# One run of 14 chunks of 128 inner rows, gated by a selection product, for the experts of a perceiver's second layer

## The chip, the cores and the metric

The kernel runs on one core of a Trainium2 chip. The metric is the device time of one execution, in microseconds, as the median of several runs. The engines are TensorE (PE; its weight loads PEld), VectorE (DVE), ScalarE (ACT), GpSimd (POOL) and SyncE (SP, which here issues transfers). Granted clock 1.00 means 2.4 GHz on TensorE, 0.50 means 1.2 GHz.

## The reference

Two layers, each a cross-attention of 4 x 128 latents to 4 x 2048 context rows (16 heads of 8), a self-attention and a mixture of experts, all with residuals. What is changed is the mixture of layer 1, with 8 routed experts of 176 inner rows, of which each token takes 2, and a shared one of 2 x 176 rows:

```python
logits = xf @ gate_w.T
scores = jax.nn.softmax(logits, axis=-1)
topw, topi = jax.lax.top_k(scores, 2)
topw = topw / (topw.sum(axis=-1, keepdims=True) + 1e-20)
wdense = zeros((T, 8)).at[arange(T)[:, None], topi].set(topw)
hg = jnp.einsum('th,ehi->eti', xf, wg)
hu = jnp.einsum('th,ehi->eti', xf, wu)
eo = jnp.einsum('eti,eih->eth', jax.nn.silu(hg) * hu, wd)
y = jnp.einsum('te,eth->th', wdense, eo)
shared = jax.nn.silu(xf @ swg) * (xf @ swu) @ swd
x = x + (y + shared)
```

## The kernel before

All work is one list of items, `PLAN`, and each engine walks it in order and does its part of each item. The list is written out by hand: `OPENING`, the steps of layer 0 with what stands after each (`AFTER`; `N` is the next chunk of the running maxima), `MIDDLE`, the steps of layer 1, and `ENDING`. So an engine's queue is the order of the list, and an item that waits on an engine holds all later items on that engine.

`ENDING` begins when the last cross-attention is summed. It holds the self-attention of batches 2 and 3 (`xturn` to `aout`, with `amax`, `aneg`, `ashift`, `attend`, `apv`, `aturn`, `aback`) and the layer 1 experts, in two groups of two batches (256 tokens each). Group 0 stands between the attention's items; group 1 comes after the last norm (`stats`, `apply`, `turn ('f', 1, 1)`) and the routing (`route 1 1`).

The 8 experts and the two halves of the shared one make 10 units of 176 rows, each cut in 2 chunks of 88. For a chunk `up1` does two float32 products (gate half into a tile of the ring `scores`, up half into one of the ring `tiles`: three PSUM banks pT0, pT1 and pX, used in turn by nearly everything else); ScalarE takes the silu of the first (`gate1`, L1493), VectorE multiplies (`hidden1`, L1867) and signals after its own end. `down1` (L1257) sums an expert's two chunks for two batches in a tile of `tiles`, and `weigh` (L1839, L1842) adds that times the token's gate to `acc`. `finish_ffn` (L1855) adds `acc` to x, and SyncE stores it (L2090). `routes` (L1793 to L1830) is a chain of small VectorE steps behind the route product (L1194), with one ScalarE exp in it; the norm's turn is L974, the copy of it L1349. The turn of an attention output is L1129, the normalising of the last cross-attention L1759. The up and down weights are loaded by SyncE at L2085 and L2086.

The layer 0 experts have the same form with 128-row chunks (`up0`, L1213) and stand here for comparison; so do the score products of the cross-attention (L1086, bf16, 128 x 128 weights, 256 columns) and the key split's difference (L1662).

Of the kernel before, what the change touches and what calls it, by code (L numbers as in the profile page):

```python
# [24 lines left out]
NT = B * T  # L25
# [20 lines left out]
U1 = E1 + 2  # L46
QSCALE = DK ** -0.5
# [5 lines left out]
ORDER1 = [E1, E1 + 1] + list(range(E1))  # L53
# [8 lines left out]
NFIRST = CONST["swap"][0]  # L62

# [56 lines left out]
def max_steps():  # L120
# [27 lines left out]
    ('score', 0, 0, 0, 1): [N, N, ('key', 1, 0), N, N],  # L148
    ('score', 0, 0, 1, 1): [N, ('split', 1, 0), ('key', 1, 1), ('split', 1, 1)],
    ('score', 0, 0, 2, 0): [N],  # L150
    ('score', 0, 0, 3, 0): [N],
    ('score', 0, 0, 3, 1): [N],
    ('pv', 0, 0, 1): [N],
    ('score', 0, 0, 4, 1): [N, ('key', 1, 2)],
    ('score', 0, 0, 5, 0): [N, ('split', 1, 2)],
    ('pv', 0, 0, 2): [('key', 1, 3), N],
# [65 lines left out]
    ('pv', 1, 0, 3): [('split', 2, 2), ('key', 2, 3), ('split', 2, 3)],  # L222
    ('score', 1, 0, 6, 0): [N, N],
# [83 lines left out]
    ('score', 2, 1, 0, 0): [N],  # L307
    ('score', 2, 1, 0, 1): [N, ('aq', 0)],
# [41 lines left out]
    ('score', 3, 0, 3, 0): [N],  # L350
    ('score', 3, 0, 3, 1): [('xturn', 2), ('stk', 0, 2), N],
# [41 lines left out]
    ('score', 3, 1, 13, 1): [('fill', 'ka3', 0)],  # L393
    ('pv', 3, 1, 10): [('turn', ('f', 0, 0)), ('stq', 1, 5)],
# [18 lines left out]
    ('pv', 4, 0, 5): [('turn', ('x', 2))],
# [14 lines left out]
    ('score', 4, 0, 14, 0): [N],  # L428
# [55 lines left out]
    ('pv', 5, 0, 5): [('mload', 5)],  # L484
# [116 lines left out]
    ('pv', 6, 1, 11): [('stq', 3, 7)],  # L601
# [4 lines left out]
    ('pv', 6, 1, 13): [('val', 7, 2), ('val', 7, 3)],  # L606
    ('score', 7, 0, 0, 0): [('fill', 'ka', 1), N],
# [194 lines left out]
def kst_no(n, half):  # L802
    return (2 * n + half + 2 * (n // B)) % 4
# [1365 lines left out]
```

## Time and profile before

| | us |
|---|---|
| median of 3 runs | 788.79 (788.47 to 793.91) |
| the profiled execution | 790.6 |
| its span, first to last instruction | 788.8 |
| TensorE busy, VectorE busy, ScalarE busy | 739.8, 590.3, 448.1 |

The time of an execution is a little longer than its span. Durations below come from the profiled execution, in microseconds from the start of its span. A busy TensorE is counted with pipelined matmuls, so back-to-back matmuls are read from their starts or from the chain that ended last, not from their own durations.

### The profile page before, as it was taken

Reading aid. Unit: us, or ns where it says so; the run is one execution under the profiler, and the core shown is the slowest. Engines: PE = TensorE matmul, PEld = TensorE weight load, DVE = VectorE, ACT = ScalarE, POOL = GpSimd, SP = SyncE. Lnnn points to the kernel's source line nnn. Section 1 sums busy time; section 2 is a strip of 40 time slices with the busy share of each in tenths; the row PEclk is TensorE's granted clock in tenths of the full one; section 3 lists DMA queues with packets and bytes.
Section 4 is the critical chain, followed back from the end, with each engine's and each line's share of the span. In section 5 each row is a group of like instructions: output and inputs, shape, how many; then the busy total and the mean of one; then the engine's idle time right before and its main releaser. Section 6 shows DMA issues by size and latency. Waiting matters only on the chain.

```text
span 788.8 us, 20465 instructions
## 1 busy us (share of the span) xinstructions
PE 739.8 (94%) x8219; PEld 479.0 (61%) x8219; DVE 590.3 (75%) x1475; ACT 448.1 (57%) x633; POOL 106.1 (13%) x116
## 2 busy tenths in 40 slices
PE   7989999999999999986989999999999999988888
PEld 3235665755576866664764566556656666755566
DVE  7988888888989555545688976887799777466655
ACT  4337676675675775655534555655655656745332
POOL 3611011021100013206003000300121000110000
PEclk9989999999999999998998999999999999999979
DMA  7643504504551000361006400262055210000000
GB/s 264 137 85 56 94 16 69 95 2 81 83 213 42 2 11 3 63 124 48 1 10 102 105 2 2 52 122 45 1 104 86 96 45 2 2 1 1 2 7 8
DMA packets 17088, 45.05 MB, mean 57 GB/s; under 512 B 6923, under 2 KB 7819, under 8 KB 16139
## 3 DMA queue, kind: packets, MB, share of 16 engines
q1 hardware_dynamic: 14979, 35.59, 22.8%
q0 software_dynamic: 1152, 4.19, 1.8%
q10 hardware_dynamic: 864, 3.96, 1.3%
q8 instruction: 66, 1.08, 0.6%
q14 instruction: 27, 0.22, 0.1%
HBM read 18.30 MB, written 0.26 MB: 24 GB/s over the span
## 4 chain that ended last, share of the span: by engine, by line
PE 74%; DVE 15%; issue 4%; ACT 2%; DMA 2%; POOL 1%; SPq 1%; DVEq 0%; ACTq 0%; POOLq 0%
PE pO L1097 13%; PE pS L1086 12%; PE pT L1030 7%; PE pS L1082 7%; PE pX L1030 4%; PE pT L1229 3%; PE pS L1213 3%; DVE mx L1684 3%; PE pT L1018 3%; DVE mx L1699 2%; PE pT L991 2%; PE pS L1246 2%; PE pT L1060 2%; PE pS L991 1%; PE pX L991 1%
## 5 line engine op out<-in xcount | busy, mean ns | idle before, releaser
L1395 ACT ACTIVATE p_sb<-pS 128x1024 f32<-128x1024 f32 x136 | 137.3, 1024 | 99.3 <-PE pS L1086 97.4
L1086 PE MATMUL pS<-qst,big 128*128 128x256 bf16 x1024 | 191.3, 274 | 0.1
L1086 PEld LDWEIGHTS pS<-qst,big 128*128 128x128 bf16 x1024 | 96.3, 98 | 87.7 <-issue 19.9
L1686 DVE CUSTOM_DVE_ANT_0 pT<-pT,mbf 128x512 f32<-128x512 f32 x167 | 115.1, 706 | 26.2 <-PE pT L1030 24.5
L1030 PE MATMUL pT<-big,qst 96*128 96x512 bf16 x320 | 123.4, 388 | 4.5 <-DVE qst L1713 1.4
L1684 DVE TENSOR_REDUCE mx<-pT 128x1 f32<-128x512 f32 x153 | 100.6, 684 | 14.5 <-PE pT L1030 13.4
L1082 PE MATMUL pS<-identb,mbf 128*128 128x512 bf16 x256 | 98.7, 386 | 0.1
L1395 ACT ACTIVATE ctx_sb<-pS 128x1024 f32<-128x1024 f32 x64 | 65.4, 1025 | 45.1 <-PE pS L1086 45.0
L1395 ACT ACTIVATE mbf<-pS 128x1024 f32<-128x1024 f32 x64 | 64.0, 1024 | 27.3 <-PE pS L1086 27.0
L1686 DVE CUSTOM_DVE_ANT_0 pX<-pX,mbf 128x512 f32<-128x512 f32 x89 | 62.9, 707 | 17.6 <-PE pX L1030 16.9
L1097 PE MATMUL pO<-p_sb,v_sb 128*9 128x128 f32 x2048 | 69.4, 273 | 0.0
L1030 PE MATMUL pX<-big,qst 96*128 96x512 bf16 x160 | 62.2, 389 | 2.2 <-DVE mx L1684 0.7
L1097 PEld LDWEIGHTS pO<-p_sb,v_sb 128*9 128x9 f32 x2048 | 50.0, 90 | 17.4 <-issue 15.5
L1684 DVE TENSOR_REDUCE mx<-pX 128x1 f32<-128x512 f32 x71 | 48.5, 684 | 5.6 <-PE pX L1030 4.6
L1970 POOL TENSOR_TENSOR kf<-kf,kp 128x512 f32<-128x512 f32 x14 | 16.5, 1182 | 237.3 <-ACT kf L1368 237.1
L1213 PE MATMUL pS<-xnt,big 128*128 128x256 f32 x144 | 41.1, 392 | 2.2 <-ACT p_sb L1395 1.4
L1030 PEld LDWEIGHTS pT<-big,qst 96*128 96x128 bf16 x320 | 31.2, 98 | 19.0 <-DVE mx L1684 4.0
L1493 ACT ACTIVATE ctx_sb<-pS 88x256 f32<-88x256 f32 x40 | 15.1, 381 | 40.9 <-PE pS L1246 36.7
L1686 DVE DVE_READ_ACCUMULATOR2_ANT mx<- 128x1 f32 x256 | 35.9, 140 | 0.2
L1082 PEld LDWEIGHTS pS<-identb,mbf 128*128 128x128 bf16 x256 | 25.3, 99 | 16.3 <-issue 12.9
L1097 PE MATMUL pO<-mbf,v_sb 128*9 128x128 f32 x1024 | 35.1, 273 | 0.0
L1097 PE MATMUL pO<-ctx_sb,v_sb 128*9 128x128 f32 x1024 | 34.9, 273 | 0.0
(279 smaller groups left out, 1207.2 us busy)
## 6 DMA issues: line engine op xcount, KB each, us to landing
big<-kp SPq DMA_DIRECT2D x384, 64.0 KB, 2.4
mraw<-in_mask POOLq DMA_DIRECT2D x8, 512.0 KB, 5.3
ctx_sb<-in_ctxt ACTq DMA_DIRECT2D x3, 1024.0 KB, 7.0
big<-in_w1t SPq DMA_DIRECT2D x1, 2304.0 KB
big<-in_w2t SPq DMA_DIRECT2D x1, 2304.0 KB
big<-in_wgu SPq DMA_DIRECT2D x1, 1760.0 KB
ctx_sb<-in_ctxt SPq DMA_DIRECT2D x4, 256.0 KB, 5.9
big<-in_wd SPq DMA_DIRECT2D x1, 880.0 KB
```

The costliest lines, as they stand in the source:

```text
L991: mm_(tile[:, cols], w, rhs, start=True, stop=True).then_inc(ready, 1)
L1018: ins = mm_(tile[:, i * 128:(i + 1) * 128], ctx_sb[:, a:a + 128], wx("wv"), start=True, stop=True)
L1030: mm_(tile[:, :], qst[0:SHIFT, b, p, h % 2, :], kst[kst_no(n, half)][0:SHIFT, pair, kc * 512:(kc + 1) * 512], start=True, stop=True).then_ ...
L1082: mm_(o, mb[:, n % 2, k], identb[:, None, :].to_broadcast([128, 4, 128]), start=True, stop=False, skip_group_check=True)
L1086: ins = mm_(o[:, i * 256:(i + 1) * 256], kst[kst_no(n, half)][:, p, k], qst[:, b, half * PU + p, :, :], start=(layer == 0), stop=True, ski ...
L1097: ins = mm_(out[32 * j:32 * j + VW, (g0 + g) * 128:(g0 + g + 1) * 128], vt[:, 4 * (g0 + g) + j, :], p[:, i, (4 * g + j) * 128:(4 * g + j + ...
L1213: mm_(tile[:, 0:256], w1_sb[:, ORDER0[i], k * 128:(k + 1) * 128], xnt[:, columns(FG[0][g])], start=True, stop=True)\
L1229: ins = mm_(tile[:, j * 128:(j + 1) * 128], hid0[g][i % 2][:, k, j * T:(j + 1) * T], w2_sb[:, ORDER0[i] * C0 + k, :], start=(j == 0 and k ...
L1395: nc.scalar.activation(p[:, i, :], tile[:, :], ACT.Exp).then_inc(free, 1)
L1684: v.tensor_reduce(mx[:, h, kc:kc + 1], tile[:, :], AX.X, ALU.max).then_inc(free, 1)
L1686: v.tensor_tensor_reduce(tile[:, :], tile[:, :], mb[:, n % 2, kc * 512:(kc + 1) * 512], 1.0, -3e38, ALU.add, ALU.max, mx[:, h, kc:kc + 1]) ...
L1970: order.step(g.tensor_tensor(f, f, kp[:, 0, ks], ALU.subtract))
```

## The change

The 1760 inner rows of the layer 1 units are taken as one run and cut into 14 chunks of 128 (the last has 96). 11 chunks hold routed rows and may cross from one expert to the next; 3 are the shared expert's (the eleventh to the fourteenth position, taken first). The gate no longer goes on the expert's output but on the inner rows: routing also splits the gates into three bf16 parts (four VectorE steps), TensorE turns them (`gt1`), ScalarE copies them, and a bf16 product with a 0/1 selection matrix (`gb`, two chunks per tile) spreads each gate over its expert's rows; VectorE multiplies the hidden rows by it (`gate_hidden`), two chunks at once. All down products of a group sum in one half of the bank `pO`, and `finish_ffn` reads it there; `acc` and `weigh` are gone for this layer. The first down of group 1 waits for the final add of group 0, as its first matmul starts the bank anew. Hidden rows have eight slots. The down weights are loaded in 32 pieces, since a chunk's rows come from several places; the selection matrix is loaded from the constants. `ENDING` is ordered anew, and some sixty entries of `AFTER`, `OPENING` and `MIDDLE` move by a few places.

```diff
+NH1 = U1 * F1
+NC1 = -(-NH1 // 128)
+GATED = E1 * F1 // 128
+OPEN1 = NC1 - GATED
+HSLOTS = 8
-ORDER1 = [E1, E1 + 1] + list(range(E1))
+ORDER1 = [*range(GATED, NC1), *range(GATED)]
...
-    ('score', 4, 0, 0, 0): [N, N],
-    ('score', 4, 0, 0, 1): [N],
-    ('score', 4, 0, 1, 0): [N],
-    ('score', 4, 0, 1, 1): [N],
+    ('score', 4, 0, 0, 1): [N, N],
+    ('score', 4, 0, 1, 1): [N, N, N],
...
 ENDING = [
-    ('xturn', 7), ('up1', 0, 0, 0), ('up1', 0, 0, 1), ('xback', 7), ('xout', 7), ('stats', ('a', 5)), ('amax', 1, 2, 0), ('up1', 0, 1, 0),
...
-    ('up1', 0, 7, 1), ('down1', 0, 6), ('ashift', 1, 3), ('up1', 0, 8, 0), ('up1', 0, 8, 1), ('attend', 1, 3, 0), ('attend', 1, 3, 1),
-    ('aout', 1, 2), ('down1', 0, 7), ('up1', 0, 9, 0), ('up1', 0, 9, 1), ('apv', 1, 3), ('aturn', 1, 3), ('aback', 1, 3), ('aout', 1, 3),
-    ('stats', ('f', 1, 1)), ('apply', ('f', 1, 1)), ('down1', 0, 8), ('down1', 0, 9), ('turn', ('f', 1, 1)), ('fin', 1, 0), ('up1', 1, 0, 0),
-    ('route', 1, 1), ('up1', 1, 0, 1), ('up1', 1, 1, 0), ('up1', 1, 1, 1), ('down1', 1, 1), ('up1', 1, 2, 0), ('up1', 1, 2, 1), ('up1', 1, 3, 0),
...
+    ('xturn', 7), ('up1', 0, 0), ('xback', 7), ('xout', 7), ('stats', ('a', 5)), ('up1', 0, 1), ('amax', 1, 2, 0), ('apply', ('a', 5)),
+    ('down1', 0, 0), ('down1', 0, 1), ('up1', 0, 2), ('turn', ('a', 5)), ('amax', 1, 2, 1), ('gt1', 0), ('aq', 5), ('ak', 5), ('swapq', 5),
+    ('av', 5), ('down1', 0, 2), ('up1', 0, 3), ('up1', 0, 4), ('gb', 0, 0), ('amax', 1, 2, 2), ('amax', 1, 2, 3), ('up1', 0, 5), ('down1', 0, 3),
+    ('swapk', 5), ('down1', 0, 4), ('stq', 5, 0), ('stq', 5, 1), ('aneg', 1, 2), ('up1', 0, 6), ('up1', 0, 7), ('ashift', 1, 2), ('up1', 0, 8),
+    ('gb', 0, 1), ('attend', 1, 2, 0), ('stq', 5, 2), ('stq', 5, 3), ('stq', 5, 4), ('attend', 1, 2, 1), ('up1', 0, 9), ('down1', 0, 5),
+    ('down1', 0, 6), ('apv', 1, 2), ('gb', 0, 2), ('aturn', 1, 2), ('stq', 5, 5), ('down1', 0, 7), ('stq', 5, 6), ('stq', 5, 7), ('up1', 0, 10),
+    ('stk', 5, 0), ('gb', 0, 3), ('up1', 0, 11), ('amax', 1, 3, 0), ('amax', 1, 3, 1), ('amax', 1, 3, 2), ('amax', 1, 3, 3), ('aneg', 1, 3),
+    ('aback', 1, 2), ('up1', 0, 12), ('down1', 0, 8), ('down1', 0, 9), ('ashift', 1, 3), ('gb', 0, 4), ('up1', 0, 13), ('attend', 1, 3, 0),
+    ('attend', 1, 3, 1), ('gb', 0, 5), ('down1', 0, 10), ('down1', 0, 11), ('aout', 1, 2), ('apv', 1, 3), ('down1', 0, 12), ('down1', 0, 13),
+    ('aturn', 1, 3), ('aback', 1, 3), ('aout', 1, 3), ('stats', ('f', 1, 1)), ('apply', ('f', 1, 1)), ('turn', ('f', 1, 1)), ('route', 1, 1),
+    ('up1', 1, 0), ('up1', 1, 1), ('up1', 1, 2), ('fin', 1, 0), ('up1', 1, 3), ('down1', 1, 0), ('gt1', 1), ('down1', 1, 1), ('down1', 1, 2),
+    ('up1', 1, 4), ('up1', 1, 5), ('up1', 1, 6), ('gb', 1, 0), ('gb', 1, 1), ('up1', 1, 7), ('up1', 1, 8), ('up1', 1, 9), ('down1', 1, 3),
+    ('gb', 1, 2), ('down1', 1, 4), ('up1', 1, 10), ('up1', 1, 11), ('up1', 1, 12), ('up1', 1, 13), ('down1', 1, 5), ('down1', 1, 6), ('gb', 1, 3),
+    ('gb', 1, 4), ('gb', 1, 5), ('down1', 1, 7), ('down1', 1, 8), ('down1', 1, 9), ('down1', 1, 10), ('down1', 1, 11), ('down1', 1, 12),
+    ('down1', 1, 13), ('fin', 1, 1),
 ]
...
+            def up1(g, s):
...
+                a, n = ORDER1[s] * 128, width1(s)
                 for w in range(2):
+                    tile, ready, free = (scores, tiles)[w].claim(("up1", g, s, w))
                     pe.wait_ge(*free)
+                    mm_(tile[0:n, 0:256], wgu_sb[:, w, a:a + n], xnt[:, columns(FG[1][g])], start=True, stop=True).then_inc(ready, 1)
+
+            def turn_parts(g):
+
+                tile, ready, free = tiles.claim(("gt1", g))
                 pe.wait_ge(*free)
+                pe.wait_ge(gparts_ready, g + 1)
+                for j, b in enumerate(FG[1][g]):
+                    ins = nc.tensor.transpose(tile[:, :].bitcast(BF16)[0:3 * E1, j * T:(j + 1) * T],
+                                              gparts[:, b, :, :].rearrange("p i e -> p (i e)"), identb[:, :])
                 ins.then_inc(ready, 1)
+
+            def spread(g, m):
...
+                tile, ready, free = tiles.claim(("gb", g, m))
+                pe.wait_ge(*free)
+                for i, c in enumerate(range(2 * m, min(2 * m + 2, GATED))):
+                    ins = mm_(tile[:, i * 256:(i + 1) * 256], select[:, c, :], gt1[:, columns(FG[1][g])], start=True, stop=True)
+                ins.then_inc(ready, 1)
+
+            def down1(g, s):
+
+                if s < OPEN1:
+                    pe.wait_ge(h_ready, g * NC1 + s + 1)
+                else:
+                    pe.wait_ge(gated_ready, g * ((GATED + 1) // 2) + (s - OPEN1) // 2 + 1)
...
+                if g == 1 and s == 0:
+                    pe.wait_ge(x_done, 1)
+                n = width1(s)
+                for j in range(2):
+                    a = (2 * g + j) * 128
+                    ins = mm_(pO[:, a:a + 128], hid1[0:n, slot1(s), j * T:(j + 1) * T], wd_sb[0:n, ORDER1[s], :],
+                              start=(s == 0 and j == 0), stop=(s == NC1 - 1), skip_group_check=True)
+                ins.then_inc(down_done, 1)
...
+                if layer:
...
+                    do(v.tensor_copy(gparts[:, bs, 0, :], gates[:, bs, 0:8]))
+                    link()
+                    each(10, gates[:, bs, 0:8], gparts[:, bs, 0, :], ALU.subtract)
+                    do(v.tensor_copy(gparts[:, bs, 1, :], rt[:, 10, bs, :]))
+                    link()
+                    v.tensor_tensor(gparts[:, bs, 2, :], rt[:, 10, bs, :], gparts[:, bs, 1, :], ALU.subtract).then_inc(gparts_ready, 1)
...
+                    dve.wait_ge(down_done, NC1 * (g + 1))
+                    new = pO[:, 2 * g * 128:(2 * g + 2) * 128].rearrange("p (b d) -> p b d", b=2)
+                    v.tensor_tensor(x_sb[:, bs, :], new, x_sb[:, bs, :], ALU.add).then_inc(x_done, 1)
...
+            def gate_hidden(g, m):
+
+                tile, full, free = tiles.full(("gb", g, m))
+                dve.wait_ge(*full)
+                a, n = slot1(OPEN1 + 2 * m), min(2, GATED - 2 * m)
+                h = hid1[:, a:a + n, :]
+                do(v.tensor_tensor(h, h, tile[:, 0:n * 256].rearrange("p (i t) -> p i t", i=n), ALU.mult))
+                link()
+                dve.sem_inc(gated_ready, 1)
                 dve.sem_inc(free, 1)
...
-            sp.dma_start(wd_sb[:, :, :], wd).then_inc(ld_ffn, 16)
+            for c, a, k, r, n in PIECES:
+                sp.dma_start(wd_sb[a:a + n, c, :], wd[r:r + n, k, :]).then_inc(ld_wd, 16)
+            sp.wait_ge(*value_ring(2 * B - 1).emptied(("val", 2 * B - 1, KC - 1)))
+            sp.dma_start(ctx_sb[0:3 * E1, 3 * S2:3 * S2 + NSEL], const[0:3 * E1, NCONST:NCONST + NSEL]).then_inc(ld_select, 16)
```

## Rows read from the trace of the kernel before

**Rows 1.** The page, busy time by engine: us, share of the span, instructions.
```profile
PE 739.8 (94%) x8219; PEld 479.0 (61%) x8219; DVE 590.3 (75%) x1475; ACT 448.1 (57%) x633; POOL 106.1 (13%) x116
```

**Rows 2.** Windows: length, PE, PEld, DVE, ACT, POOL busy, then clock, DMA share, GB/s.
```profile
600.00:695.00 95.00, 94.86 (x1323) 62.88 (x1321) 66.33 (x196) 59.29 (x77) 2.93 (x7) 1.00 0.15 40
695.00:744.00 49.00, 42.49 (x346) 28.84 (x335) 33.49 (x94) 22.08 (x42) 2.19 (x6) 1.00 0.00 1
744.00:762.45 18.45, 12.30 (x54) 9.23 (x46) 10.47 (x45) 5.27 (x9) 0.70 (x1) 0.72 0.02 8
762.45:786.70 24.25, 23.03 (x144) 19.26 (x144) 12.40 (x34) 6.09 (x16) 0.00 (x0) 1.00 0.00 1
```

**Rows 3.** The chain that ended last, from 690: start, us on it, what.
```profile
690.48 0.22 PE pS L1086 x2
...
764.50 0.43 PE pS L1246 x2
...
767.95 0.89 PE pT L1257 x8
```

**Rows 4.** Timeline from 740: start, us, instruction, [idle before, and what ended it].
```profile
744.99 0.63 PE L1129 MATMUL pT<-cst,o_sb 128*128 128x128 f32 x4 [0.80 <-ACT o_sb L1418]
...
748.25 3.62 PE L1257 MATMUL pT<-big,ctx_sb 88*128 88x128 f32 x16
...
751.66 0.63 PE L974 MATMUL pX<-cst,xn 128*128 128x128 f32 x2
...
754.61 0.86 PE L1194 MATMUL pT<-sm_sb,xnt 128*128 128x8 f32 x4
...
760.21 0.17 DVE L1830 TENSOR_TENSOR gates<-kf,r1c 128x16 f32<-128x16 f32 x1
...
761.91 0.42 DVE L1867 TENSOR_TENSOR ctx_sb<-ctx_sb,pT 88x256 f32<-88x256 f32 x1 [0.31 <-DVE ctx_sb L1867]
...
762.45 2.05 PE L1257 MATMUL pX<-big,ctx_sb 88*128 88x128 f32 x16 [3.07 <-DVEq L1869]
```

**Rows 5.** The chain that ended last, from 355, a layer 0 up product.
```profile
383.66 0.87 PE pS L1213 x4
```

**Rows 6.** Weight loads of L1213 and of L1246: min/median/max ns, first and last start.
```profile
L1213 PEld LDWEIGHTS pS<-xnt,big x144: 186/190/246, 289.8 to 408.0; 128*128 128x128 f32 x144
...
L1246 PEld LDWEIGHTS pS<-xnt,big x80: 152/157/270, 696.4 to 782.7; 128*88 128x88 f32 x80
```

**Rows 7.** VectorE's groups by shape, whole span: count | busy us, mean ns | idle before.
```profile
L1842 DVE SCALAR_TENSOR_TENSOR mbf<-pT,gates,mbf 128x128 f32<-128x128 f32 x48 | 14.6, 346 | 11.8 <-PE pT L1229 7.2 <-PE pT L1257 3.7 <-DVE ctx_sb L1867 0.5
...
L1662 DVE TENSOR_TENSOR kf<-kf,kp 128x512 f32<-128x512 f32 x10 | 6.9, 688 | 0.3 <-ACT kf L1368 0.2
...
L1789 DVE TENSOR_TENSOR kf<-kf 128x16 f32<-128x16 f32 x6 | 1.0, 174 | 0.2
```

**Rows 8.** Timeline from 690, VectorE right after the last routing step of group 0.
```profile
697.01 0.26 DVE L1759 RECIPROCAL rden<-pT 128x16 f32<-128x16 f32 x1
```

**Rows 9.** Windows of L1246, then L1257 (PE, PEld), then L1867 (DVE) alone.
```profile
695.00:744.00 49.00, 20.56 (x80) 11.22 (x80) 1.00 0.00 1
...
695.00:744.00 49.00, 8.42 (x64) 7.85 (x64) 1.00 0.00 1
...
695.00:744.00 49.00, 7.97 (x20) 1.00 0.00 1
```

**Rows 10.** Timeline of SyncE's transfers from 560: start, us, issue.
```profile
625.21 1.87 SPq L2086 DMA_DIRECT2D big<-in_wd  x1
```

**Rows 11.** Windows of 1 us around two falls of the clock; columns as in rows 2.
```profile
366.00:367.00 1.00, 0.13 (x1) 0.12 (x2) 0.83 (x5) 0.00 (x0) 0.13 (x1) 0.50 0.00 0
...
372.00:373.00 1.00, 1.00 (x12) 0.56 (x12) 0.33 (x1) 0.11 (x1) 0.94 (x1) 0.92 0.00 0
...
747.00:748.00 1.00, 0.53 (x2) 0.36 (x3) 0.29 (x1) 0.00 (x0) 0.00 (x0) 0.81 0.00 0
...
757.00:758.00 1.00, 1.00 (x4) 0.62 (x3) 0.83 (x6) 0.93 (x2) 0.00 (x0) 0.56 0.00 0
```

More of the change, by code:

```diff
@@ L62 @@
 NFIRST = CONST["swap"][0]
+NSEL = GATED * 64
 ATT = {}
@@ L221 @@
     ('score', 1, 0, 5, 1): [N],
-    ('pv', 1, 0, 3): [('split', 2, 2), ('key', 2, 3), ('split', 2, 3)],
-    ('score', 1, 0, 6, 0): [N, N],
+    ('pv', 1, 0, 3): [('split', 2, 2), ('key', 2, 3), N, N, ('split', 2, 3)],
     ('score', 1, 0, 6, 1): [('xback', 0)],
@@ L611 @@
     ('pv', 6, 1, 14): [('stk', 3, 0)],
-    ('pv', 6, 1, 15): [('take', 6)],
-    ('score', 7, 0, 2, 0): [N],
+    ('score', 7, 0, 2, 0): [N, ('take', 6)],
     ('score', 7, 0, 2, 1): [N],
@@ L799, with width1, slot1, pieces @@
         _users[home(key)] = key
+def width1(s):
+    c = ORDER1[s]
+    return min(128, NH1 - c * 128)
+def slot1(s):
+    return (s + HSLOTS - OPEN1) % HSLOTS
+def pieces():
+    edges = sorted({*range(0, NH1, 128), *range(0, NH1, CW1), NH1})
+    return [(lo // 128, lo % 128, lo // CW1, lo % CW1, hi - lo) for lo, hi in zip(edges, edges[1:])]
+PIECES = pieces()
+PREVIOUS1, _users = {}, {}
+for _n in range(2 * NC1):
+    PREVIOUS1[divmod(_n, NC1)] = _users.get(slot1(_n % NC1))
+    _users[slot1(_n % NC1)] = _n
 def kst_no(n, half):
@@ new lines, in down1 @@
+            def down1(g, s):
[3 more added lines that the diff above has]
+                    pe.wait_ge(gated_ready, g * ((GATED + 1) // 2) + (s - OPEN1) // 2 + 1)
+                if g == 0 and s == 0:
+                    pe.wait_ge(ld_wd, 16 * len(PIECES))
+                    pe.wait_ge(o_taken, TAKEN["take", 2 * B - 1] + 1)
+                if g == 1 and s == 0:
[6 more added lines that the diff above has]
+                ins.then_inc(down_done, 1)
@@ L1337, in _ @@
                     up1(*at)
+                elif kind == "gt1":
+                    turn_parts(*at)
+                elif kind == "gb":
+                    spread(*at)
                 elif kind == "down1":
@@ L1536, in _ @@
                     gelu(*at)
+                elif kind == "gt1":
+                    take_parts(*at)
                 elif kind == "up1":
@@ L1945, in _ @@
                     hidden1(*at)
[L1946 to L1947 removed]
+                elif kind == "gb":
+                    gate_hidden(*at)
                 elif kind == "fin":
@@ L2117, in constants @@
     out["own16"] = r[:, None] % H == np.arange(H)[None, :]
-    return np.concatenate([np.asarray(out[k], np.float32) for k in CONST], axis=1)
+    expert = np.arange(GATED * 128)[::2] // F1
+    pair = np.array([0x3F803F80], np.uint32).view(np.float32)[0]
+    select = np.zeros((128, NSEL), np.float32)
+    for e in range(E1):
+        select[[e, E1 + e, 2 * E1 + e]] = np.where(expert == e, pair, np.float32(0))
+    return np.concatenate([*(np.asarray(out[k], np.float32) for k in CONST), select], axis=1)
 def attention_weights(wq, wk, wv, wo, bq, bk, bv, bo):
```

196 lines of the change are left out of this document (87 added, 109 removed), and 7 rows, old and new, of tables (ENDING, MIDDLE).

## The prediction

> **What bounds the kernel now.** I read first the busy shares: TensorE is busy 94% of the span [rows 1]. Then the stretches, as an average says nothing of the end: in the 95 us before the ending TensorE is busy 94.86 at full clock, so there nothing is to be had except by taking matmuls away, and the change takes none there. The ending, where the changed experts run, has three stretches [rows 2]. From 695 to 744, call it A, the first group's experts (batches 0 and 1) run between the self-attention of batches 2 and 3; TensorE is busy 42.5 of 49, VectorE 33.5. From 744 to 762.45, B, the last attention output, the norm, the routing and the first two experts of the second group pass one after the other; TensorE has 12.3 of 18.45, much of it at the low clock. From 762.45 to the end of the last add, C, the other experts of the second group run alone: TensorE 23.0 of 24.25, VectorE half idle.
>
> Third, the chain that ended last, for C: it is TensorE from start to end, in a fixed beat. A chunk's up product (gate and up halves, four instructions since float32 takes two each) takes two pieces of 0.43, an expert's down product (eight instructions) 0.89; so an expert takes 4 x 0.43 + 0.89 = 2.62 and eight of them 21 us [rows 3]. Fourth, the timeline of B: it is latency. The norm's turn stands behind sixteen down matmuls, the routing product behind four up matmuls; then come the routing's small VectorE steps, and only then the hidden rows for which the first down product has waited 3.07 us [rows 4].
>
> **The change, part by part.**
>
> *Chunks of 128 in place of 88.* 1760 inner rows become 14 chunks in place of 20. A matmul's time here goes by the columns streamed, and these stay: 256 for up, 128 for down. Layer 0's up product, with 128 weight columns and 256 streamed, runs four instructions in 0.87 [rows 5], 0.217 each, as the 88-column one of layer 1 does; a down instruction takes a beat of 0.89 / 8 = 0.111, and more contraction rows add no column. So a chunk costs 0.866 + 4 x 0.111 = 1.31 us as before, and per group TensorE sheds 6 x 1.31 = 7.9 us.
>
> The load of the weights does grow, 157 to 190 ns [rows 6]. It hides as long as it is shorter than the instruction's beat, 0.215. The Trainium skill, "TensorE: Matmul & The Clock Gate", section on LDWEIGHTS, says that the load goes by the columns and not by the contraction rows; the rows agree, 33 ns for 40 columns. By that rule the new up products come close to being bound by their loads, which speaks against the change: a rival below.
>
> *The selection product.* Per group 11 bf16 matmuls of 256 columns spread the gates over the inner rows. The nearest row, bf16 128x128 with 256 columns, gives 0.11 each [rows 3], so 1.2 us, and two small turns (gt1) some 0.15. Net of these TensorE sheds 7.9 - 1.35 = 6.5 us per group.
>
> *VectorE.* Before, a hidden-row product takes 0.42, and 0.31 in which it waits for its own end before it signals: 0.73 [rows 4]. The weighing takes 0.35 for each of two batches per expert [rows 7]; I count 0.66 a pair where they follow each other. After, 14 products of 128x256, still 0.73 since time goes by the 256 columns, then 5 gate products of 512 columns and one of 256. A 128x512 product takes 0.69 [rows 7], so with the wait 1.0, and 0.73 for the short one. Per group: before 20 x 0.73 + 0.7 + 8 x 0.66 = 20.6, after 14 x 0.73 + 5 x 1.0 + 0.73 = 15.95. Added in each routing: four small steps that split the gates into three bf16 parts, at 0.175 and a gap of 0.03 [rows 7], 0.85 us. They stand in the routing itself, and what is queued behind them on VectorE waits: in A the normalising of the last cross-attention, which today starts with no idle time before it [rows 8], so A starts 0.85 late; in B the hidden rows.
>
> *A.* In it TensorE does 80 up instructions (20 chunks) and 64 down (eight experts) [rows 9]: 80 x 0.216 + 64 x 0.111 = 24.4 us. After: 56 up and 56 down instructions, 18.3, and 1.35 for gates: 19.7. That is 4.8 less (all 14 downs now fall in A; before, the last two experts' fell in B). VectorE in A: 20 products [rows 9], one copy and six weighings, 14.6 + 4.6 = 19.2 before, 15.95 + 0.85 = 16.8 after, 2.4 less. A is neither's alone, and the attention's steps have waits of their own; the ends are -4.8 (TensorE sets it) and +0.9 (latency sets it, and the four steps are added). Going through the new list item by item with these durations, the last attention output's turn comes at 742.0 where it was 745.0 [rows 4], near VectorE's figure. I take -3.0. One pair of ScalarE table loads goes (no silu falls between the last exps and that batch's copy any more); TensorE had up products to do meanwhile, so nothing for that.
>
> *B*, counted from that turn in the old time. All of the first group's downs now come ahead of it, so the norm's turn no longer queues: -0.35. The routing is put ahead of the up products: its matmuls end 1.8 earlier in all, at 753.7 in place of 755.47. The VectorE chain of 4.9 and the added 0.85 end at 759.5 [rows 4]. Then three hidden products and, new, the first group's final add (fin, 0.42 and a wait), since the first down of group 1 may only start when pO has been read: 2.7 us, 762.2 against 762.45. By then four chunks are up in both orders (at the low clock they take 2.2 each). B gives -0.25; with its ends, -1.8 if fin and the four steps cost nothing, +1 if all of it runs at the low clock.
>
> *C.* Left for TensorE: 14 downs of 0.446 = 6.2, ten chunks up, 8.66, gates 1.35: 16.25. VectorE has 11 products and the gates, 8.0 + 5.7 = 13.8, under it. At the end the last three gate products stand in a row behind the last hidden product, while TensorE still does seven downs; the last down and the add come about 0.9 after TensorE's stream would end. So 17.1, from 762.2 to 779.3, against 24.2 to 786.7 [rows 2]: -7.1. Ends: -8 if TensorE never waits, -3 if it waits a gate product at each of four places (a rival).
>
> *Loads.* The down weights come in 32 pieces in place of one, and the selection matrix in one, all from SyncE's queue after 625. Behind them stands only the output of 753. If each piece kept the queue as long as the whole matrix does now, 1.87 [rows 10], they would be out by 685, before A. Cost nothing; without that cover the first down would wait.
>
> *The order elsewhere.* Some sixty entries in the hand-written order of layers 0 and 1 move by a few places (maxima, masks, key splits). Per engine most keep their order, and where TensorE is full [rows 2] a moved entry can only make a hole. I take 0, within -2 and +2.
>
> **Sum**: -3.0 - 0.25 - 7.1 = -10.4. The profiled execution took 790.6 (span 788.8), so 780.2; the median of the runs is 1.8 under it, so **778.4**.
>
> **Rivals.**
> 1. *The ending's first part is latency.* For it: VectorE and TensorE both idle in A [rows 2], and the routing's four steps sit on the path. Against: at most steps of A the next item stands behind another in a queue. A gives +0.9 in place of -3.0: 782.3.
> 2. *The three PSUM tiles couple TensorE to VectorE in C.* Up halves, gates and gt1 share them, so TensorE can be three tiles ahead at most; each gate product keeps its tile for 1.0. For it: VectorE's 13.8 is close to 16.25. Against: ups come in threes with downs between. Four waits of 1.0: 782.4.
> 3. *The clock* (this ends slower). It fell to 0.50 (1.2 GHz) within 747 to 748, when TensorE had had little but one output's turns since 745 [rows 4], and rose within 757 to 758, some 10 us after it was busy again at 748; elsewhere work came back within 366 to 367 and the clock rose within 372 to 373, 5 us after [rows 11]. The change takes the sixteen downs out of just that stretch and leaves TensorE nearly idle from the turn to the routing. If the rise came only after C, C's 16.25 of work would take twice as long: 778.4 + 16.3 = 794.7. It decides from 10.4 us of C's work at half clock on. Against: from 752.4 there are the routing and four chunks of up products nearly without a gap, and 5 to 10 us from there is before C or at its start. The Trainium skill, "TensorE: Matmul & The Clock Gate", section "Why this matters for your kernels", says likewise that gaps between matmuls bring the half clock back; the fall at 747 agrees.
> 4. *The weight loads show.* 190 against a beat of 215 leaves 25 ns. If instead the 33 ns were added to each of the 112 up instructions: +3.7, 782.1. Against: layer 0's product has that size and the same beat [rows 5].
> 5. *The order elsewhere gains* 2 to 4: about 775.
>
> **How the numbers follow.** Forecast 0.62, rivals in order 0.13, 0.08, 0.08, 0.03, 0.06. About 1% (7.9 us) is what a measurement tells from no change; 780.9 and 796.7 are the bounds. Of the forecast's cases 0.58 lie under 780.9, and rival 5's 0.06: faster 0.64. Rival 3 with a loss in the order on top passes 796.7 with 0.04; the rest, 0.32, is within 1%. The forecast alone spans 774 to 783. With the bounds of A, C and the order the range goes from 772.5 to 786, leaving out most of rival 3.
>
> **What would show it.** Ups of about 0.86 per chunk and downs of 0.45 in a tight beat; the routing product right behind the norm's turn; in C about 17 us from the first down to the final add, TensorE busy 16 of them; the last attention's turn some 3 us sooner after 695. Wrong it would be if TensorE waited for the gate products again and again in C, if the granted clock were still 0.50 when the first down of group 1 starts, if A were as long as now, or if the stretch up to 695 had changed by over 2 us.

## The result, and the profile after

On the same chip the changed kernel takes 780.51 us (median of four, 779.03 to 781.19) where the kernel before takes 791.35 (788.47 to 794.73): the ratio is 0.9865 with a 95% interval from 0.9833 to 0.9897, 10.8 us or 1.35% faster. A second set of runs gave 0.9864 (0.9839 to 0.9888). The profiled execution took 779.03 us, its span 777.2 against 788.8. (The shared expert's chunks are the twelfth to the fourteenth of the run, not from the eleventh on, as the section on the change has it.)

The page: TensorE's busy time falls by 13.9 us, VectorE's by 7.0 (answers to [rows 1]).

```profile
PE 725.9 (93%) x8149; PEld 469.4 (60%) x8149; DVE 583.3 (75%) x1449; ACT 442.5 (57%) x621; POOL 106.5 (14%) x116
```

The same three stretches in both kernels, each from its own marks: A from the last cross-attention's turn to the last attention output's turn, B from there to the first down product of group 1, C to the end of the final add. Columns as in [rows 2]; first the kernel before.

```profile
696.05:744.99 48.94, 42.44 (x335) 28.84 (x336) 32.95 (x89) 21.95 (x42) 1.99 (x5) 1.00 0.00 1
744.99:762.45 17.46, 12.11 (x46) 9.21 (x46) 10.12 (x44) 4.68 (x8) 0.70 (x1) 0.71 0.03 8
762.45:786.66 24.21, 23.03 (x144) 19.26 (x144) 12.40 (x34) 6.09 (x16) 0.00 (x0) 1.00 0.00 1
```

The changed kernel:

```profile
600.00:695.70 95.70, 94.76 (x1321) 62.70 (x1320) 66.96 (x200) 59.83 (x79) 3.13 (x8) 1.00 0.15 39
695.70:740.48 44.78, 39.01 (x317) 27.47 (x318) 30.85 (x80) 19.29 (x36) 2.02 (x5) 1.00 0.00 1
740.48:756.98 16.50, 8.72 (x31) 6.13 (x30) 9.36 (x44) 3.40 (x7) 0.70 (x1) 0.79 0.00 0
756.98:775.06 18.08, 17.62 (x109) 14.89 (x109) 8.68 (x18) 4.20 (x11) 0.00 (x0) 1.00 0.03 9
```

So the span's 11.6 us come from A (-4.2), B (-1.0) and C (-6.1); up to A's start it is 0.3. What A and C lose is close to what TensorE sheds in them (3.4 and 5.4); the 0.7 or so beyond it in each is idle time of TensorE that went.

Timeline of B, changed kernel (answers to [rows 4]): the turn; the norm's turn, which now waits for its own data; the routing product; the last gates step and the first of the four split steps; the third hidden product; the first group's final add; the first down product, for which TensorE has been idle for 1.43, until that add has ended.

```profile
740.48 0.60 PE L1147 MATMUL pT<-cst,o_sb 128*128 128x128 f32 x4
746.39 0.66 PE L992 MATMUL pT<-cst,xn 128*128 128x128 f32 x2 [2.71 <-DVE xn L1623]
747.60 0.99 PE L1212 MATMUL pT<-sm_sb,xnt 128*128 128x8 f32 x4 [0.55 <-issue]
753.28 0.17 DVE L1886 TENSOR_TENSOR gates<-kf,r1c 128x16 f32<-128x16 f32 x1
753.49 0.17 DVE L1891 CAST ctx_sb<-gates 128x16 bf16<-128x16 f32 x1
755.75 0.42 DVE L1932 TENSOR_TENSOR ctx_sb<-ctx_sb,pT 96x256 f32<-96x256 f32 x1 [0.34 <-ACT ctx_sb L1547]
756.41 0.42 DVE L1922 TENSOR_TENSOR x_sb<-pO,x_sb 128x256 f32<-128x256 f32 x1 [0.24 <-DVE ctx_sb L1932]
756.98 0.68 PE L1301 MATMUL pO<-big,ctx_sb 128*128 128x128 f32 x4 [1.43 <-DVE x_sb L1922]
```

The chain that ended last, in C (answers to [rows 3]): TensorE without a break. An up half takes 0.43 with 128 weight columns as it did with 88, a down product 0.44. The gate products (L1284) are the odd ones: 0.32 for the first pair, and the float32 product behind them 0.2 more than its beat.

```profile
761.12 0.43 PE pT L1264 x2
761.56 0.32 PE pT L1284 x2
761.88 0.22 PE pX L1284 x2
762.09 0.63 PE pS L1264 x2
...
764.88 0.44 PE pO L1301 x4
765.33 0.32 PE pT L1284 x2
765.65 0.64 PE pO L1301 x4
...
771.28 3.33 PE pO L1301 x28
774.64 0.42 DVE x_sb L1922
```

The clock, in windows of 1 us (answers to [rows 11]): at half in B, rising within 752 to 753, before C.

```profile
746.00:747.00 1.00, 0.61 (x2) 0.36 (x2) 0.50 (x2) 0.00 (x0) 0.00 (x0) 0.50 0.00 0
...
752.00:753.00 1.00, 1.00 (x5) 0.80 (x4) 0.83 (x6) 0.00 (x0) 0.00 (x0) 0.86 0.00 0
...
757.00:758.00 1.00, 1.00 (x7) 0.77 (x8) 0.16 (x1) 0.09 (x1) 0.00 (x0) 1.00 0.25 85
```

SyncE's issues after 600 (answer to [rows 10]): the 32 pieces are out by 641, long before A.

```profile
624.88 16.07 SPq L2163 DMA_DIRECT2D big<-in_wd  x32
```

### The profile page after: what moved, and what is told of

It reads as the page before. It is cut to its first block, busy times and chain, and to the rows that moved or that the text cites. A ratio compares the mean times of both kernels' runs of the same rounds, so it can differ in the third digit from the quotient of the medians.

```text
span 777.2 us, 20269 instructions
## 1 busy us (share of the span) xinstructions
PE 725.9 (93%) x8149; PEld 469.4 (60%) x8149; DVE 583.3 (75%) x1449; ACT 442.5 (57%) x621; POOL 106.5 (14%) x116
## 4 chain that ended last, share of the span: by engine, by line
PE 74%; DVE 16%; issue 3%; ACT 2%; DMA 2%; SPq 1%; POOL 1%; DVEq 0%; ACTq 0%; POOLq 0%
PE pO L1115 14%; PE pS L1104 12%; PE pT L1048 8%; PE pS L1100 7%; PE pX L1048 4%; PE pT L1247 4%; PE pS L1231 3%; DVE mx L1740 3%; PE pT L1036 2%; DVE mx L1755 2%; PE pT L1009 2%; PE pO L1301 2%; DVE qst L1769 2%; PE pT L1078 1%; SPq L2131 1%
## 5 line engine op out<-in xcount | busy, mean ns | idle before, releaser
L1048 PE MATMUL pT<-big,qst 96*128 96x512 bf16 x318 | 120.8, 386 | 4.9 <-DVE qst L1769 1.8
L1442 ACT ACTIVATE mbf<-pS 128x1024 f32<-128x1024 f32 x64 | 64.0, 1024 | 27.6 <-PE pS L1104 27.4
L1048 PEld LDWEIGHTS pT<-big,qst 96*128 96x128 bf16 x318 | 30.9, 97 | 20.5 <-issue 3.8
L2037 POOL TENSOR_TENSOR rstd<-ve,mhalf 128x2 f32<-128x2 f32 (+2 forms) x13 | 9.3, 717 | 182.1 <-DVE ve L1615 182.1
```

Of the source, the lines that this page charges most:

```text
L1048: mm_(tile[:, :], qst[0:SHIFT, b, p, h % 2, :], kst[kst_no(n, half)][0:SHIFT, pair, kc * 512:(kc + 1) * 512], start=True, stop=True).then_ ...
L1442: nc.scalar.activation(p[:, i, :], tile[:, :], ACT.Exp).then_inc(free, 1)
```

## Experiments

The theory under test: the gain is TensorE's time per chunk, 1.31 us, times six chunks a group, less the price of the gating. Rivals: the order, VectorE (which lost the weighing), the three PSUM tiles. All results in one table; A, B, C in us from each one's profile, ratios against the kernel before on the same chip with 95% intervals. A star marks a stretch in which the granted clock was at half for 3 to 7 us, apart from the usual fall in B; more on that below.

| kernel | median us | ratio | A | B | C |
|---|---|---|---|---|---|
| before | 789.76 to 791.35 | 1 | 48.94 | 17.46 | 24.21 |
| changed | 780.51 | 0.9865 (0.9833, 0.9897) | 44.77 | 16.50 | 18.08 |
| 1 chunks of 88 | 801.71 | 1.0147 (1.0111, 1.0184) | 54.81 | 16.51 | 30.90* |
| 2 no gates | 772.23 | 0.9778 (0.9750, 0.9806) | 41.11 | 15.78 | 15.58 |
| 3 old lists | 780.30 | 0.9888 (0.9850, 0.9927) | 44.78 | 16.51 | 18.08 |
| 4 before, new order | 789.60 | 0.9992 (0.9973, 1.0010) | 49.98 | 15.98 | 24.21 |
| 5 gates apart | 781.08 (one run) | | 44.71 | 16.52 | 20.52* |
| 6 early add | 777.37 (one run) | | 44.78 | 14.92 | 18.01 |
| 7 split later | 782.36 (one run) | | 45.61* | 16.50 | 19.77* |
| 8 warm products | 780.30 (one run) | | 44.71 | 15.94 | 21.07* |
| 9 changed, again | 780.07 | 0.9864 (0.9839, 0.9888) | 44.69 | 16.51 | 18.08 |
| 10 early add, timed | 778.70 | 0.9847 (0.9827, 0.9868) | 46.37* | 14.92 | 18.01 |
| 11 downs between ups | 777.68 | 0.9831 (0.9805, 0.9857) | 46.52* | 14.19 | 18.02 |
| 12 the same, warm | 781.47 | 0.9872 (0.9849, 0.9895) | 46.55* | 15.60 | 18.00 |

Where nothing touched a stretch, and no star stands, it came out the same within 0.1 us, so a single profile tells a stretch's change far better than the medians do.

**1. The same, in chunks of 88.** The ending was written out anew for 20 chunks and 8 gate products.

```diff
-NC1 = -(-NH1 // 128)
-GATED = E1 * F1 // 128
+NC1 = -(-NH1 // CW1)
+GATED = E1 * F1 // CW1
...
-                a, n = ORDER1[s] * 128, width1(s)
+                a, n = ORDER1[s] * CW1, width1(s)
...
```

> The changed kernel with everything of the change kept (one run of inner rows, selection product, one bank for the sum, all downs of the first group ahead of the last attention) except the size: 20 chunks of 88 rows, so 8 gate products per group in place of 6. If the gain is TensorE's time per chunk (1.31 us each, no matter how many rows), group 1 has 6 chunks and 5 selection matmuls more in the last stretch: 6 x 1.31 + 5 x 0.11 = +8.4, so it takes about 26.5 us in place of 18.1, and the first group's part 3 to 8 us more: 792 to 797 in all, at or above the kernel before. If the gain comes from the order and from the weighing that VectorE lost, not from the size: within 2 us of 780.5.

Slower than the kernel before by 1.5%, where the rival said 780.5, and slower than the 792 to 797 expected. Rows: A, C and two windows of 1 us.

```profile
695.97:750.78 54.81, 47.67 (x369) 32.68 (x370) 34.90 (x88) 21.12 (x42) 2.02 (x5) 1.00 0.01 1
...
767.29:798.19 30.90, 30.44 (x162) 22.91 (x162) 12.75 (x26) 6.43 (x17) 0.00 (x0) 0.89 0.02 5
...
768.00:769.00 1.00, 1.00 (x6) 0.80 (x6) 0.00 (x0) 0.36 (x1) 0.00 (x0) 0.50 0.39 131
...
775.00:776.00 1.00, 1.00 (x6) 0.45 (x5) 0.51 (x2) 0.38 (x1) 0.00 (x0) 1.00 0.00 0
```

In A TensorE is busy 8.7 us more (47.67 against 39.01; 8.4 by the count), VectorE 4.1 (34.90 against 30.85), and A is 10.0 longer, beyond the 3 to 8 expected: A goes with TensorE. C overshoots: 30.9 against 26.5. There the clock fell a second time, from about 767.7 to 774.6; at full clock those 6.9 us are half, so C would be 27.4 by this estimate. The 0.9 that is left is near what the gate products explain: C visits the bf16 products eight times here and four times in the changed kernel, at 0.3 each by experiment 5. The size of the chunk carries the gain.

**2. The gates left out.** The list loses every `gt1` and `gb`, the routing its split.

```diff
-                if s < OPEN1:
-                    pe.wait_ge(h_ready, g * NC1 + s + 1)
-                else:
-                    pe.wait_ge(gated_ready, g * ((GATED + 1) // 2) + (s - OPEN1) // 2 + 1)
+                pe.wait_ge(h_ready, g * NC1 + s + 1)
...
```

> The changed kernel with the gating of the experts left out (no split of the gates, no selection product, no product of the hidden rows with the gates; every expert is added ungated). If TensorE sets the last stretch, it sheds the selection's time alone: 1.35 us by the count of the prediction, about 2.7 if the waits of 0.2 to 0.3 that stand at each of five passages between the bf16 and the float32 products are the price of the passage. The stretch before it, from the last attention output's turn to the first down product, loses the four split steps, 0.85. The first group's part loses between 0.8 and 2.4. In all 775 to 778. If VectorE's gate products hold TensorE back through the three PSUM tiles, the last stretch loses 4 us or more: 774 or less.

```profile
695.72:736.83 41.11, 36.01 (x303) 26.77 (x304) 26.33 (x70) 18.77 (x35) 2.02 (x5) 1.00 0.00 1
736.83:752.61 15.78, 9.32 (x32) 6.75 (x30) 8.72 (x40) 3.40 (x7) 0.70 (x1) 0.68 0.00 1
752.61:768.19 15.58, 15.12 (x96) 13.89 (x96) 4.81 (x12) 3.83 (x10) 0.00 (x0) 1.00 0.03 9
```

C loses 2.50, near the 2.7 with the passages, and all of it is TensorE's busy time (17.62 to 15.12); VectorE's rival needed 4. The passages in C are four, not the five expected: `gt1`, and the gate products in three places of the list. So the 1.15 beyond the count is 0.29 each. B loses 0.72. A loses 3.66, beyond the expected 2.4; TensorE sheds 3.00 there, more than twice the 1.35 counted. The whole gating costs 6.9 us by the profiles, and the median, 772.23, is under the 775 to 778 expected.

**3. The old order ahead of the ending.**

```diff
...
-    ('score', 0, 0, 1, 1): [N, ('split', 1, 0), ('key', 1, 1)],
-    ('score', 0, 0, 2, 0): [('split', 1, 1), N, N],
+    ('score', 0, 0, 1, 1): [N, ('split', 1, 0), ('key', 1, 1), ('split', 1, 1)],
+    ('score', 0, 0, 2, 0): [N],
...
```

> The changed kernel with the hand-written order of the layers ahead of the ending put back to that of the kernel before. If the order elsewhere is worth nothing: 780.5 within 2 us, the last cross-attention's turn within 1 us of 695.7. If part of the gain came from there: 2 to 4 us slower, all of it ahead of 696.

The medians agree (780.30 and 780.51). The last cross-attention's turn came at 693.88, outside the 1 us expected, but the thirteen other profiles of this study have it anywhere between 694.6 and 697.5, so one profile tells nothing under some 2 us here.

**4. The new order in the old kernel.**

```diff
-('apv', 1, 3), ('aturn', 1, 3),
+('apv', 1, 3), ('down1', 0, 8), ('down1', 0, 9), ('aturn', 1, 3),
...
-('apply', ('f', 1, 1)), ('down1', 0, 8), ('down1', 0, 9), ('turn', ('f', 1, 1)), ('fin', 1, 0), ('up1', 1, 0, 0), ('route', 1, 1),
+('apply', ('f', 1, 1)), ('turn', ('f', 1, 1)), ('fin', 1, 0), ('route', 1, 1), ('up1', 1, 0, 0),
```

> The kernel before with the changed kernel's order around the second routing: the last two experts' down products of the first group ahead of the last attention output's turn, the routing product ahead of the up products; chunks of 88 and the weighing stay. If that order gives what the prediction counted: from the turn to the first down product of group 1 about 2.1 us less (0.35 at the norm's turn, 1.8 at the routing), 15.3 in place of 17.5, and up to 1.8 us more ahead of the turn, as sixteen down products move there: between -2 and 0 in all, 789 to 791. If the order, not the chunks, gives the gain: 785 or less.

A +1.04, B -1.48 (some -2.1 expected), C as it was: nothing in all (0.9992). The order alone gives none of the gain.

**5. The gate products apart.** Three more visits to the bf16 products in C: seven in place of four (the expectation counts eight and five, the difference is the same).

```diff
-('up1', 1, 5), ('up1', 1, 6), ('gb', 1, 0), ('gb', 1, 1),
+('up1', 1, 5), ('gb', 1, 0), ('up1', 1, 6), ('gb', 1, 1),
...
-('down1', 1, 5), ('down1', 1, 6), ('gb', 1, 3), ('gb', 1, 4), ('gb', 1, 5),
+('gb', 1, 3), ('down1', 1, 5), ('gb', 1, 4), ('down1', 1, 6), ('gb', 1, 5),
```

> The changed kernel with the gate products of group 1 each put alone among the float32 products: eight passages into the bf16 products and back in the last stretch in place of five, the same matmuls otherwise. Without the gating the last stretch lost 2.5 us of TensorE's time where the count of its matmuls gives 1.35, so 1.15 over five passages, 0.23 each; the part of the first group lost 3.0, so 1.65 over seven, 0.24 each. If that is the price of a passage: 3 x 0.23 = +0.7, the last stretch 18.8 in place of 18.08. If the passages cost nothing and the surplus came from elsewhere (VectorE's products, the waits for tiles): 18.1, or other than +0.7 with TensorE idle in between.

C came out at 20.52: here too the clock fell, from about 756.9 to 760.3. The part behind it is clean. From the first gate product to the end the changed kernel takes 775.06 - 761.56 = 13.50; this one 777.12 - 761.86 = 15.26, in which one up product (0.86) comes after that point rather than before it. That leaves 0.90 for three visits, 0.30 each, as experiment 2 has it with four. Its chain shows where: the gate pair takes 0.32 where a second pair in a row takes 0.22 (761.88 above), and the float32 pair behind it 0.63 in place of 0.43.

```profile
761.86 0.32 PE pT L1284 x2
762.18 0.63 PE pS L1264 x2
```

This shows the price of a visit, not that the type makes it: these products also differ in their weights, and the last section shows that those decide.

**6 and 10. The first group's final add ahead of the routing.**

```diff
-('turn', ('f', 1, 1)), ('route', 1, 1), ('up1', 1, 0), ('up1', 1, 1), ('up1', 1, 2), ('fin', 1, 0), ('up1', 1, 3),
+('turn', ('f', 1, 1)), ('fin', 1, 0), ('route', 1, 1), ('up1', 1, 0), ('up1', 1, 1), ('up1', 1, 2), ('up1', 1, 3),
```

> The changed kernel with the first group's final add ahead of the second routing on VectorE in place of behind the third hidden product of group 1. If the first down product of group 1 waits for nothing but that add, it then follows the first hidden product, 2.1 us sooner (14.4 us after the turn in place of 16.5); the three downs go by VectorE's 0.77 per hidden product, and TensorE takes up its up products 1.7 to 1.9 us sooner, so from the turn to the end 32.7 to 32.9 us in place of 34.58. If VectorE, not the add's place, sets that stretch: 0.66 less, the add and its gap alone, 33.9.

> The changed kernel with the first group's final add ahead of the second routing, as in the look before: from the turn to the end 32.9 us in place of 34.6, so 1.65 less than the changed kernel beside it, 778.9. A second fall of the clock would show as 2 to 3.5 more in the last stretch; TensorE idles 1.5 us less ahead of the first down product, so if that idleness brings it on, it comes less often here.

B + C is 32.93 in both profiles, 1.65 less: the first down product had waited for that add and not for VectorE's row of products. It now comes 14.92 after the turn, not 14.4: ahead of it in TensorE's queue stands the fourth up product, whose tile VectorE frees. Timed, 1.4 less than the changed kernel beside it (778.70, 780.07).

**7. The split of the gates later.** The four steps become an item of their own, `parts`.

```diff
-('up1', 0, 1), ('amax', 1, 2, 0),
+('up1', 0, 1), ('parts', 0), ('amax', 1, 2, 0),
...
-('up1', 1, 2), ('fin', 1, 0),
+('up1', 1, 2), ('parts', 1), ('fin', 1, 0),
```

> The changed kernel with the four steps that split the gates moved out of the routing: in the first group behind the second hidden product, in the second behind the third. The prediction put them on the path in both places, 0.85 us each. If so: the first group's part 43.9 in place of 44.77, the second stretch 15.7 in place of 16.50. If the first group's part is TensorE's (six chunks more added 8.7 us of TensorE's time there and 10.0 to its length), the steps are covered there: 44.6 to 44.9; the second stretch still loses 0.8.

B did not move, though both cases had it 0.8 shorter: the steps still stood ahead of the final add, so for the first down product they were as late as before. A can't be compared, as the clock fell in it (from about 719 to 722.5). What shows is the wait at A's start, in the list of TensorE's waits (for what, us, times, longest), changed kernel and this one:

```profile
PE pT L1155 <- DVE on_t L1820: 1.2, 1, 1.2
```

```profile
PE pT L1155 <- DVE on_t L1820: 0.5, 1, 0.5
```

So the steps do hold up A's start, by 0.7.

**8. Products to keep the clock up.** Six behind the last attention output's turn, ten ahead of the norm's turn.

```diff
+                some = mhalf[:, :].bitcast(BF16)
+                for k in range(n):
+                    ins = mm_(tile[0:2 * B, 0:512], some, some[:, None, :].to_broadcast([128, 512 // (2 * B), 2 * B]), start=True, stop=True)
...
+('aturn', 1, 3), ('busy', 0, 6), ('aback', 1, 3), ('aout', 1, 3), ('busy', 1, 10),
```

> The changed kernel with sixteen bf16 products of 512 columns (0.21 us each at full clock), whose results nothing reads, in TensorE's idle time between the last attention output's turn and the norm's turn. If TensorE's idleness there brings the clock down, it stays at 1.00: the norm's turn takes 0.33 in place of 0.66, the routing product 0.5 in place of 1.0, and from the turn to the first down product 15.6 to 15.8 us pass in place of 16.50; the rest as before. If the clock falls all the same, 16.5 stays, or more where a product delays the turn.

B lost 0.56: the clock stayed up until 754.8. But TensorE was then through with its up products earlier and idle for longer ahead of C, and there the clock fell:

```profile
746.00:747.00 1.00, 0.70 (x5) 0.73 (x6) 0.08 (x1) 0.16 (x1) 0.00 (x0) 1.00 0.00 0
752.00:753.00 1.00, 0.00 (x0) 0.00 (x0) 0.86 (x4) 0.00 (x0) 0.00 (x0) 1.00 0.00 0
754.00:755.00 1.00, 0.00 (x0) 0.00 (x0) 0.72 (x2) 0.23 (x1) 0.00 (x0) 0.89 0.03 8
758.00:759.00 1.00, 1.00 (x5) 0.91 (x5) 0.00 (x0) 0.00 (x0) 0.00 (x0) 0.50 0.00 0
```

C took 21.07, 3 more. So a fall in dense work cost 3.0 here, where doing without the one under VectorE's routing gave 0.56. That the longer idle time brought it on is not shown: in experiments 1, 5 and 7 the clock fell around C's start without these products.

**9. The changed kernel again.**

> The changed kernel once more, beside the next three: 779 to 781.5. In four of ten kernels profiled so far with the new second group the granted clock fell a second time just after the first down product of group 1, for 4 to 7 us, which cost them 2 to 3.5; in the changed kernel's own profile it did not. If its runs differ among themselves by that, the longer ones have the lower mean clock.

(The "four of ten" should read four of eight: two of the ten have the old second group. The falls of these four lasted 3.4 to 6.9 us, at some 1.5 to 3.4 us each, and began between 0.5 ahead of the first down product and 1.4 behind it.) No extra fall in this profile either. Its runs differ as expected: from 777.95 at a mean clock of 0.982 to 781.83 at 0.974.

**11 and 12. The early add with the first downs between the ups.** In group 1 the split also moves behind the fourth hidden product; then the same with 32 warming products, whose results nothing reads.

```diff
-    ('up1', 1, 0), ('up1', 1, 1), ('up1', 1, 2), ('fin', 1, 0), ('up1', 1, 3), ('down1', 1, 0), ('gt1', 1), ('down1', 1, 1), ('down1', 1, 2),
-    ('up1', 1, 4), ('up1', 1, 5), ('up1', 1, 6),
+    ('up1', 1, 0), ('up1', 1, 1), ('up1', 1, 2), ('up1', 1, 3), ('down1', 1, 0), ('parts', 1), ('up1', 1, 4), ('down1', 1, 1), ('up1', 1, 5),
+    ('gt1', 1), ('down1', 1, 2), ('up1', 1, 6),
```

> As the kernel with the early final add, and in group 1 the split of the gates behind the fourth hidden product and the first three down products between the up products, so that TensorE doesn't wait for three hidden products in a row. If TensorE's work sets the last part: it takes up its stream at the first hidden product, 14.0 us after the turn, and from the turn to the end 31.7 to 32.4 us pass (34.58 in the changed kernel, 32.93 with the early add alone); some 2.5 less than the changed kernel beside it. If VectorE's row of hidden and gate products sets it: 32.9 as before.

> The same with products whose results nothing reads in TensorE's idle times from the last turn to the first down product (six, ten and sixteen of them). With sixteen in the first part of that stretch alone the clock did not fall there, which gave 0.56, but fell right behind the first down product, which cost about 3. If idleness ahead of C is what decides, filling it too keeps the clock at 1.00 to the end: 0.5 to 0.8 less than without, 31.2 to 31.7 from the turn to the end. If the fall only moves on, 33 or more.

Without the warming products B + C is 32.21, in the expected range, 2.4 less than the changed kernel, and so is the median beside it (777.68, 780.07); against the kernel before the ratio is 0.9831. The intervals of the two against before overlap; the profiles show the step. Its A held a fall from about 699.9 to 703.3, which cost 1.75. With them B + C is 33.61, where 31.2 to 31.7 was expected. The clock did stay at 1.00 from the last turn to the end of this profile, but sixteen of the products (3.65 us) stand behind the third up product, and the fourth starts only behind them: B is 15.60, 1.4 more than without. Whether fewer would pay was not tried.

## Why the prediction held, and which of its terms missed

Difference forecast -10.4, measured -10.8 by the medians and -11.6 between the profiles. The mechanism was right, TensorE's time per chunk less the gating; but the sum was better than its terms: A and B gave 1.2 and 0.7 more than forecast, C 1.0 less, and that these misses partly cancel is luck.

- **Chunk steps.** As forecast: 0.43 per up half, 0.44 per down product, and experiment 1 gives TensorE's 8.7 us in A for six chunks and five selection matmuls (8.4). The larger weight load hides inside the beat: 0.43 per up half leaves nothing for it (rival 4 falls). In C the account closes: 7.9 for six chunks less 2.5 for the gates is the 5.4 that TensorE sheds.
- **The selection product** was mis-sized: 1.35 us per group, by 0.11 a matmul; measured 2.5 in C and 3.0 in A (experiment 2). What was put at nothing is the passage, 0.3 us each time TensorE goes to the gate products and back (experiment 5): four in C, 1.2, and with the 1.35 that is the 2.5. The row the price was taken from has weights of 128 x 128, the gate products have weights of 24 rows, and that is where the passage comes from (last section). A has seven visits, three of them next to other products with narrow weights; its 3.0 is not broken down further.
- **A**: -3.0 forecast, -4.2 measured. I took a value near VectorE's figure; A goes with TensorE (-3.4 busy, -4.8 forecast), as experiment 1 shows. The other 0.7 is idle time of TensorE that went; what ended it is open. The four split steps do delay its start, by 0.7 (0.85 forecast), and rival 1, latency, would have made A 0.9 longer.
- **B**: -0.25 forecast, -0.96 measured. The routing steps (5.7) and the hidden products with the add (2.7) came as forecast; the routing product's end came 2.4 sooner after the turn, not 1.8, since the norm's turn was 0.8 sooner in place of 0.35. An up chunk at the low clock took 1.8 (748.45 to 750.29), not 2.2, which changed nothing. Rival 2's tiles bind here rather than in C: at 754.85 the fourth up product has waited 1.24 for VectorE to free one, though the add ended later and set the stretch.
- **C**: -7.1 forecast, -6.1 measured. TensorE 17.62 in place of 16.25, by the passages; the tail behind it 0.46 in place of 0.9. TensorE waited for no tile in C (17.62 busy and the tail are all of it), so rival 2 falls there.
- **Loads and the order elsewhere**: nothing, as forecast (rows above, experiment 3), though an order's effect under 2 us would not show.
- **The clock** (rival 3): it rose before C in the changed kernel's two profiles, 4 us after the up products had begun. The rival was real all the same: in experiments 1, 5, 7 and 8 the clock was at half in C, for falls that began from 0.5 us ahead of C's start to 1.4 behind it, at some 1.5 to 3.4 us each, far under the 16.3 priced. How often an execution of the changed kernel has one, its two profiles can't tell.
- **The base**: the forecast's median took 1.8 off for the profiled run of before, by three runs of 788.79. Later medians of before were 789.76 (13 runs) to 791.35, so 778.4 came out 2.1 under the 780.51 measured, though the difference was near.

## What to carry to other kernels

Where TensorE sets a stretch, filling all 128 rows of each chunk pays its whole beat per chunk saved, and what the new form adds must be priced with the passages to narrow weights and back, not by its matmuls alone: take the price from a row with weights of the same shape, and put products with narrow weights together. Look at what the first instruction of the dense part waits for; here a small add in the wrong place of a queue was worth 1.65 us. Judge such steps by stretches of the profile, as single runs of one kernel here scatter by 4 to 6 us.

## What the runs showed of the hardware

**Passages to narrow weights and back.** Matmuls (PE) and weight loads (PEld) of the changed kernel: three products of A, then a pair of gate products in C with the float32 products behind it. `128*128` or `24*128` are the rows and columns of the weights.

```profile
720.20 0.60 PE L1264 MATMUL pS<-xnt,big 128*128 128x256 f32 x2
...
728.48 0.38 PE L1182 MATMUL pT<-keepb,identb 128*128 128x512 bf16 x1
...
736.97 0.28 PE L1284 MATMUL pT<-ctx_sb 24*128 24x256 bf16 x1
...
761.49 0.39 PE L1284 MATMUL pT<-ctx_sb 24*128 24x256 bf16 x2
...
762.02 0.70 PE L1264 MATMUL pS<-xnt,big 128*128 128x256 f32 x2
762.56 0.59 PE L1264 MATMUL pT<-xnt,big 128*128 128x256 f32 x2
```

```profile
720.09 0.30 PEld L1264 LDWEIGHTS pS<-xnt,big 128*128 128x128 f32 x2
...
728.27 0.10 PEld L1182 LDWEIGHTS pT<-keepb,identb 128*128 128x128 bf16 x1
...
736.97 0.09 PEld L1284 LDWEIGHTS pT<-ctx_sb 24*128 24x128 bf16 x1 [0.21 <-issue]
...
761.49 0.11 PEld L1284 LDWEIGHTS pT<-ctx_sb 24*128 24x128 bf16 x2 [0.33 <-issue]
...
762.02 0.30 PEld L1264 LDWEIGHTS pS<-xnt,big 128*128 128x128 f32 x2 [0.21 <-issue]
762.35 0.41 PEld L1264 LDWEIGHTS pT<-xnt,big 128*128 128x128 f32 x2
```

In the beat a load starts ahead of its matmul (762.35 against 762.56). Into the gate products and back it starts with it (761.49, 762.02), after an idle 0.33 and 0.21. About 0.1 shows going in and 0.2 coming back, which is the 0.3.

The change of type is not what costs. The float32 product at 720.20 stands behind a bf16 pair with 128 x 128 weights that started at 719.98, the bf16 product at 728.48 behind a float32 pair that started at 728.05. Both loads start ahead (720.09, 728.27), and both matmuls come on the beat, 0.22 and 0.43 after that pair. The gate product at 736.97 stands behind a bf16 pair with 128 x 128 weights (736.65), so the type stays; yet load and matmul start together, and it comes after 0.32 in place of 0.22. The whole trace agrees: at full clock there are about a hundred passages each way between the two types with weights of 96 rows and columns or more, at no cost in the median; into weights of 9 or 24 rows, or of 8 to 32 columns, it is 0.09 from products of either type. The trace of before has the same 0.09, so the price could have been read there.

The Trainium skill, "TensorE: Matmul & The Clock Gate", section "Step-by-step: what each phase is for", says that the next tile's weights load while this tile's matmul runs; the trace agrees between products with wide weights, of one type or of two, and not where the weights turn narrow or wide again. Why the load is held back there was not tested.

**Falls of the clock differ between executions of one kernel.** Two profiles of the early add have A at 44.78 and 46.37. The second holds a fall, from about 699.9 to 703.3, after TensorE was nearly idle from 698 to 699; it is the one difference found between the two in the ending. The first has the same idle times in the same place (1.24 and 0.56 ahead of two small products) and no fall, so the idle time alone did not decide. The rows are those of the second. The other extra falls are of kernels profiled once each. Longer runs of one kernel have the lower mean clock (experiment 9).

```profile
698.00:699.00 1.00, 0.05 (x1) 0.08 (x1) 0.93 (x4) 0.00 (x0) 0.00 (x0) 1.00 0.02 8
700.00:701.00 1.00, 1.00 (x4) 0.91 (x5) 0.40 (x2) 0.00 (x0) 0.00 (x0) 0.50 0.00 0
```
